# Small loads awaited apart, the first normalisation ahead of a copy, and silu's table loaded early, in a decoder layer

### What is the reference?

```python
x = x + attn(layernorm(x))        # mixes over the 4 leading rows, not over the 512
x = x + xattn(layernorm(x), ctx, ctx, mask)
x = x + ffn(layernorm(x))
# attn:  u = silu(x W_in^T + b_in); gamma = sigmoid(weight)
#        h_t = (1 - gamma) h_{t-1} + u_t;  tanh((gamma h) W_out^T + b_out)   (the FFT's causal convolution)
# xattn: Q = q Wq^T + bq; K = ctx Wk^T + bk; V = ctx Wv^T + bv; softmax(mask(Q K^T / 16)) V
# ffn:   shared silu(x G^T) * (x U^T) D^T, and the two best of 8 experts by sigmoid(x R^T + routing_bias)
```

### Which lines change?

The columns get a semaphore of their own, and ScalarE's sigmoid and VectorE's copy of bk wait for that alone. The other four small loads are issued by SyncE behind w_out and are awaited by VectorE ahead of the bias of v. The first normalisation stands ahead of the copy of bk. ScalarE runs a silu on gamma's weight right after the sigmoid, into a tile that nobody reads. Table loads are put in by the compiler, ahead of the first function that needs another table.

```diff
@@ -29,7 +29,7 @@
 
 LAST_FROM = (TOP_K - 1) * B * S // P
 EPS = 1e-5
-SMALL = 5
+SMALL = 4
 
 
 MASKED = -1e30
@@ -179,6 +179,7 @@
         best = sb("best", [P, TOP_K, NT])
         row_const = sb("row_const", [P, NT])
         a_c = sb("a_c", [P, DC + 1])
+        ahead = sb("silu_ahead", [P, DC])
         first = sb("first", [P, NT])
         total = sb("total", [P, NT])
 
@@ -199,6 +200,7 @@
 
         s_x = [sem(f"x_loaded{t}") for t in range(B)]
         s_w = {n: sem(f"{n}_loaded") for n in names}
+        s_col = sem("columns_loaded")
         s_small, s_ctx = sem("small_loaded"), [sem(f"ctx_loaded{t}") for t in range(B)]
         s_shw, s_zero, s_zeroed = (sem(n) for n in ("shared_loaded", "zero_tile", "slots_zeroed"))
         s_raw = [sem(f"gate_up_loaded{e}") for e in range(E)]
@@ -287,6 +289,10 @@
             context(0)
             sp.dma_start(w1["w_v"], chunked(a["wvT"])).then_inc(s_w["w_v"], 16)
             sp.dma_start(w1["w_out"], chunked(a["w_outT"])).then_inc(s_w["w_out"], 16)
+            sp.dma_start(bias_v[:, :], spread(a["bv"], D)).then_inc(s_small, 16)
+            sp.dma_start(bias_out[:, :], spread(a["b_out"], D)).then_inc(s_small, 16)
+            sp.dma_start(bias_route[:, :], spread(a["routing_bias"], E)).then_inc(s_small, 16)
+            sp.dma_start(router[:, :, :], chunked(a["routerT"])).then_inc(s_small, 16)
             for t in range(1, B):
                 rows_of(t)
                 context(t)
@@ -437,13 +443,11 @@
         def _(act):
 
             act.sem_inc(s_ey, 2)
-            act.dma_start(columns[:, :, :], a["columns"]).then_inc(s_small, 16)
-            act.dma_start(bias_out[:, :], spread(a["b_out"], D)).then_inc(s_small, 16)
-            act.dma_start(bias_v[:, :], spread(a["bv"], D)).then_inc(s_small, 16)
-            act.dma_start(bias_route[:, :], spread(a["routing_bias"], E)).then_inc(s_small, 16)
-            act.dma_start(router[:, :, :], chunked(a["routerT"])).then_inc(s_small, 16)
-            act.wait_ge(s_small, 16 * SMALL)
+            act.dma_start(columns[:, :, :], a["columns"]).then_inc(s_col, 16)
+            act.wait_ge(s_col, 16)
             nc.scalar.activation(gamma[:, :], gamma_w, ACT.Sigmoid).then_inc(s_gamma, 1)
+
+            nc.scalar.activation(ahead[:, :], gamma_w, ACT.Silu)
             def copy_turned(dst, at, s_turned, n, s_done):
                 act.wait_ge(s_turned, n)
                 nc.scalar.activation(dst, bank[at][:, :], ACT.Copy).then_inc(s_done, 1)
@@ -686,9 +690,9 @@
             norm_stats(batch_tiles(x, 0), st0, s_st0)
             dve.wait_ge(s_st0, 1)
             norm_moments(QT, st0, mv0, s_mv0, s_ve0, 0)
-            dve.wait_ge(s_small, 16 * SMALL)
+            first_norm(0)
+            dve.wait_ge(s_col, 16)
             nc.vector.tensor_copy(bk_spread, bias_k.unsqueeze(2).to_broadcast([P, DC, P])).then_inc(s_spread, 1)
-            first_norm(0)
             dve.wait_ge(s_wT, 1)
             nc.vector.tensor_copy(wk_plain, bank[4][:, :].rearrange("p (c n) -> p c n", c=DC)).then_inc(s_wkp, 1)
             copy_turned(xn0T[:, 1, :], 1, s_x0T, 2, s_x0Tv)
@@ -705,6 +709,7 @@
             dve.wait_ge(s_decay, 1)
             for c in range(DC):
                 sum_h(0, c)
+            dve.wait_ge(s_small, 16 * SMALL)
             value(0, 0)
             value(0, 1)
             dve.wait_ge(s_x[1], 16)
```

### What does the profiler show before the change?

One profiled execution on the slowest core, in us unless ns is written; L12 is line 12 of the kernel. 1 busy time (PEld: TensorE's weight loads), 2 busy tenths in 40 slices (PEclk: granted clock), 3 DMA queues, 4 the chain that ended last, 5 costly groups with the idle time before them and its releaser, 6 DMA issues.

```text
span 459.4 us, 6487 instructions
## 1 busy us (share of the span) xinstructions
PE 423.0 (92%) x1978; PEld 334.3 (73%) x1979; DVE 225.4 (49%) x555; ACT 152.9 (33%) x288; POOL 131.2 (29%) x125
## 2 busy tenths in 40 slices
PE   1798998899999989999999999999999999999960
PEld 1686665467777778777878888888888888888840
DVE  2378775568878659447473432233223332233310
ACT  1222332575555551416243322222223222222210
POOL 3032332110101101788701332332223322332230
PEclk9999999999999999999999999999999999999995
DMA  7999430000000072525564342333333333333226
GB/s 223 397 315 279 162 104 0 11 20 11 19 12 11 1 269 96 186 81 173 194 195 161 48 57 47 58 46 54 51 50 55 47 56 46 57 46 51 30 23 194
DMA packets 37462, 45.25 MB, mean 98 GB/s; under 512 B 3361, under 2 KB 30753, under 8 KB 37409
## 3 DMA queue, kind: packets, MB, share of 16 engines
q1 hardware_dynamic: 29440, 35.34, 24.6%
q0 software_dynamic: 7152, 9.34, 12.8%
q10 hardware_dynamic: 848, 0.28, 0.4%
HBM read 28.24 MB, written 18.82 MB: 102 GB/s over the span
## 4 chain that ended last, share of the span: by engine, by line
PE 58%; issue 19%; POOL 9%; DVE 5%; DMA 3%; ACT 2%; POOLq 1%; ACTq 0%; DVEq 0%; SPq 0%
PE bank L968 50%; POOL slot_in L418 8%; PE bank L1220 4%; DMA router<-in_routerT 2%; PE bank L1199 2%; PE bank L1150 2%; PE bank L975 1%; DVE work L637 1%; DMA slot_in<-rows_all,slot 1%; POOL rs L387 1%; ACT L546 1%; DVE st L624 0%; DVE work L823 0%; DMA work<-slot_in 0%; POOLq L42 0%
## 5 line engine op out<-in xcount | busy, mean ns | idle before, releaser
L427 POOL DMA_INDIRECT sums<-work x39 | 62.0, 1589 | 155.5 <-ACT work L588 153.0
L942 DVE COPY work<-bank 128x512 f32<-128x512 f32 x39 | 27.0, 692 | 103.5 <-PE bank L1220 103.5
L968 PE MATMUL bank<-ew_down,work 128*128 x312 | 73.8, 379 | 0.9 <-DVE work L942 0.9
L968 PE MATMUL bank<-ew_high,row_high 128*128 x156 | 71.7, 460 | 0.0
L968 PEld LDWEIGHTS bank<-ew_down,work 128*128 128x128 f32 x312 | 59.0, 189 | 10.6 <-issue 1.1
L968 PE MATMUL bank<-ew_high,row_rest 128*128 x156 | 61.9, 397 | 0.0
L968 PE MATMUL bank<-ew_rest,row_high 128*128 x156 | 61.5, 394 | 0.0
L588 ACT ACTIVATE work<-bank,work 128x256 f32<-128x256 f32 x39 | 18.5, 474 | 115.8 <-PE bank L968 103.8
L387 POOL TENSOR_TENSOR rs<-mv,minus_half 128x1 f32<-128x1 f32 (+1 forms) x24 | 17.5, 730 | 115.6 <-DVE mv L632 115.6
L418 POOL DMA_INDIRECT slot_in<-rows_all,slot x32 | 38.9, 1216 | 27.3 <-DVE rows_all L890 17.9
L938 DVE TENSOR_TENSOR work<-work,bank 128x512 f32<-128x512 f32 x39 | 26.8, 688 | 19.2 <-PE bank L968 19.2
(11 more groups left out here) (143 smaller groups left out, 639.8 us busy)
## 6 DMA issues: line engine op xcount, KB each, us to landing
slot_in<-pad_row SPq DMA_DIRECT2D x1, 5031.0 KB, 28.4
work<-slot_in SPq DMA_DIRECT2D x39, 129.0 KB, 2.1
ew_gu<-in_gate_w SPq DMA_DIRECT2D x8, 512.0 KB, 7.2
ew_gu<-in_up_w SPq DMA_DIRECT2D x8, 512.0 KB, 8.3
ew_down<-in_down_w SPq DMA_DIRECT2D x8, 512.0 KB, 4.7
x<-in_x SPq DMA_DIRECT2D x4, 512.0 KB, 8.1
sums<-x SPq DMA_DIRECT2D x4, 512.0 KB, 3.6
ctx_late<-in_ctxT SPq DMA_DIRECT2D x3, 512.0 KB, 8.9
```

What stands on the lines that cost most here:

```text
L427: nc.gpsimd.indirect_dma_start(out=sums, out_offset=bass.IndirectOffsetOnAxis(ap=slot_row[r][:, D:D + 1].bitcast(I32), axis=0), in_=ex_y[: ...
L942: nc.vector.tensor_copy(ex_hidT, bank[5][:, :].rearrange("p (a b) -> p a b", a=IC)).then_inc(s_ehTc, 1)
L968: ins = mm(dst, lhsT, rhs, start=(n == 0), stop=(n == len(pairs) - 1))
```

### How long did it take before?

| | us |
|---|---|
| median of 3 runs | 460.75 (460.15 to 461.0) |
| the profiled execution | 461.21 |
| its span | 459.4 |
| PE busy | 423.0 (92%) |
| DVE busy | 225.4 (49%) |
| ACT busy | 152.9 (33%) |
| POOL busy | 131.2 (29%) |

### Did it help?

Change in run time: -0.96%.

| kernel | median us | lowest to highest | ratio to before |
|---|---|---|---|
| before | 460.45 | 459.57 to 461.0 | |
| changed | 456.08 | 455.22 to 456.61 | 0.9904 (0.989 to 0.9918) |

The profiled execution of the changed kernel took 456.61 us, the slowest of its four, with a span of 454.8.

The account below looks back on a forecast made before the run. It took the first 36 us, where loads and the first normalisation feed TensorE, as where the change acts: 460.75 less 2.81 of TensorE idle time less 0.2 for w_q gave 457.7 us, range 456.7 to 459.3.

Parts of the forecast that it names:

- the 2.81 us in which TensorE idled: Before the first turn of normalised rows: the idle time goes altogether, first turn at 11.05 instead of 13.85 us.
- a slightly earlier w_q: Early load queues: with 0.28 MB less in them, w_q may land some 0.3 us sooner; 0.2 taken.
- The cause of the gain: First normalisation: VectorE, ready at 8.11 us, starts nothing until the last of five small loads lands at 12.19.
- the price of what TensorE does next: After the first turn: TensorE works without a gap up to 34.8 us; the next turn's 0.48 us wait moves along.
- the zeros: ScalarE and VectorE: silu's table load delayed silu about 0.2 us, counted 0; the copy of bk goes behind the normalisation.
- the later stages only move: After the early part: later stages follow each other, with no time of their own.
- The way to a slower kernel: Queue behind w_out: four loads stall, v's bias lands after about 28 us, time near 463 us; slower 0.04.

Follow-up runs that it names:

- the changed kernel without its two small parts: The changed kernel with no silu on gamma's weight and the copy of bk again ahead of the first normalisation: 455.48 us, ratio 0.9894.

### Why was the prediction wrong?

The prediction said 457.7 us: 460.75 less the 2.81 us in which TensorE idled in front of the first turn of rows (the transposes of the first normalised rows), less 0.2 for a slightly earlier w_q. Measured were 456.08 us, 0.6 below its range of 456.7 to 459.3. Of the 1.7 us between the two, 0.3 is the kernel before itself, whose median is now 460.45; the gain was 4.4 us where 3.0 were forecast.

**The cause of the gain was the one named.** VectorE stood from 6.91 to 12.21 us behind a wait for five small loads, of which it needed one, and TensorE stood behind VectorE. With that wait split, the normalisation first and silu's table early, and the other loads left where they had been, the kernel took 456.70 us, 3.75 below before: most of the 4.4. With only the loads moved it took 461.08, none of it.

**The step that failed was the price of what TensorE does next.** The sum took TensorE's work from the first turn of rows to the product with w_in as a block of fixed length that only moves. It is not fixed. In eight profiled executions the same instructions took 6.92 us before, 7.63 in the changed kernel, and between 4.78 and 6.79 elsewhere, by how many of them ran at the slower pace. The clearest sign are the eight fold products (w_k with w_q, equal work each): at the slower pace one takes 634 ns, at the faster 379. In front of the first turn before, TensorE had been idle for 2.81 us. Where the kernel before was changed in nothing but that TensorE turned the identity twelve times in that gap, with no use for the result, all eight fold products took 379 ns, the block fell to 4.78 us and the time to 458.26: 2.2 us from pace alone, the first turn still at 13.80. The trace's first record of the full clock starts at 12.89 us there, at 18.25 in the kernel before and at 15.28 in the changed one, each time where the durations change. So a removed gap can give back, beside its own length, some of the slow pace behind it. With the wait split and the loads left early, the first turn came 3.00 us sooner and the product with w_in 3.65, the 0.65 more being pace; the forecast had only the 3.0.

The Trainium skill, "TensorE: Matmul & The Clock Gate", section "What's actually happening", states that the array is throttled by default and that recent activity releases it, with 1.2 and 2.4 GHz as its two states. By that rule the filled gap would quicken the fold products, and the runs agree: 634 and 379 ns, a spacing of 0.43 and 0.22 us, and only a matmul during which the level changes lies between.

**The second step that failed was the size of w_q's move.** The forecast let w_q land some 0.3 us sooner, and counted 0.2. In the changed kernel w_k and w_q were turned by 7.45 us, where w_q's turn had begun at 9.92, and the first turn of rows came at 9.43 instead of the 11.05 that was forecast. The small loads cost the early queues far more than their 0.28 MB: with the two bias loads (128 KB each) alone put back, w_q took 8.4 us from issue to landing instead of 4.2, its turn waited until 10.28 us and the kernel took 457.15; with the two fine loads alone put back (routing bias and router), which have more packets but 12 KB in all, w_q took 5.6 us and the kernel 455.47. In the profiled execution of the changed kernel little of the move is seen, though. When w_q landed early there, TensorE idled again, 1.98 us in front of the first turn, and stayed at the lower pace up to 15.28 us: the changed kernel reached the product with w_in at 17.06 us, and the kernel with the small loads early, whose first turn was 1.42 us later but followed w_q's without a pause, and whose full clock is recorded from 13.99, at 17.12. The two other kernels with both bias loads late and the wait split reached it at 15.87 and 15.89. Over all executions the moved loads are worth 0.6 us (456.70 against 456.08), within the intervals of the two (0.9902 to 0.9943 and 0.989 to 0.9918); against the bias loads early, the changed kernel without its two small parts is faster beyond the intervals (0.9875 to 0.9913 and 0.9916 to 0.9956). The kernels with neither bias load in the early queues have medians of 455.47, 455.48 and 456.08 us, those with both 456.70 and 457.15, so the move is worth between 0.6 and 1.7 us by these medians.

**Right were the zeros.** silu's early table load and the place of the copy of bk were counted as nothing; with both undone the kernel took 455.48 us. silu came 0.1 us later behind its product (the forecast had 0.2), and the copy fitted into VectorE's wait for the root. The Trainium skill, "ScalarE: Activation LUTs", section "What ACT_TABLE_LOAD costs", puts the load at about 1283 ns, and the trace has 1.28 us. Right was also that the later stages only move: 3.71 us at the product with w_in, 3.91 at the first expert rows, 3.90 at the last product. The way to a slower kernel that the forecast feared, the bias of v landing after 28 us in the queue behind w_out, did not come near: its load was issued at 4.41 us (the forecast had about 7), landed 6.4 us later at 10.8 and was read at 22.57.

**What stays open** is why the full clock comes when it does. In the changed kernel it is recorded from 15.28 us, behind all eight fold products, in that kernel without its two small parts from 13.12, with three of the eight at the faster pace; TensorE had done nearly the same up to there (turns of w_k and w_q from 5.51 and 5.39 us, of rows from 9.43 and 9.22), and the product with w_in came at 17.06 and at 15.89 us. The executions of the changed kernel lie at 455.22, 455.77, 456.39 and 456.61 us, those of the one without the small parts at 455.27, 455.41, 455.55 and 456.48, so about 1 us between executions of one kernel would fit the same cause; only one execution of each is profiled, so this is argued and not shown. Open is also why the bias loads are so slow.

### What carries over to other kernels?

A semaphore that counts several loads makes every reader wait for the last one: in the profile, look for an engine whose idle time ends with a load that it doesn't read (here the copy of the columns, released by the router). Then price the gap with what follows it: idle time in front of short TensorE work cost its own length here and could cost pace afterwards (2.2 us), so compare equal matmuls by their mean ns before taking the rest of the chain as fixed. And an early load that removes one wait may open another (here 1.98 us in front of the first turn); follow it to the next product that both kernels share, here the one with w_in.

### What did the hardware show that had not been expected?

- Twelve turns of the identity, with no use for the result, made a kernel 2.2 us faster (460.51 us, measured beside it, to 458.26), by bringing the fold products behind them from a mean of 576 ns to 379.
- Two bias loads of 128 KB each, whose 128 rows all come from the same 1 KB, held up a 256 KB weight load issued beside them by about 4 us (8.4 us to landing instead of 4.2). With them early the queues moved 121 GB/s from 5 to 6 us and 222 from 7 to 8, against 363 and 386 in the changed kernel, where the bias and fine loads come behind w_out and the rate falls to 118 and 70 from 9 to 11 us. With the two fine loads alone early the first microsecond is as slow (128), but the rate is back at 364 from 7 to 8:

```profile
5.00:6.00 1.00, 0.49 (x3) 0.52 (x4) 1.00 (x4) 0.76 (x2) 0.00 (x0) 1.00 1.09 363
...
9.00:10.00 1.00, 0.57 (x3) 0.57 (x4) 1.00 (x4) 0.00 (x0) 0.00 (x0) 1.00 0.91 118
10.00:11.00 1.00, 1.00 (x7) 1.00 (x6) 0.18 (x1) 0.42 (x1) 0.00 (x0) 1.00 0.75 70
```

Those are the windows of the changed kernel; the last column is GB/s, the one ahead of it the share of the DMA engines that was busy. Moving the loads moved the slow stretch to a place where TensorE waits for no load.
- SyncE's two issues of w_v and w_out took 1.07 + 2.46 = 3.53 us before and 0.94 in the changed kernel. In all four kernels with the bias loads early they took 3.2 to 3.6 us together, in the other four 0.9 to 1.2, so long issues of the large loads went together with the bias loads being early.
